# Between layers 2 and 3: order of conditional waits, of loads and of one transpose

**Profiler page.** One profiled execution on the slowest core, in us unless ns is written; L12 is line 12 of the kernel. 1 busy time (PEld: TensorE's weight loads), 2 busy tenths in 40 slices (PEclk: granted clock), 3 DMA queues, 4 the chain that ended last, 5 costly groups with the idle time before them and its releaser, 6 DMA issues.

```text
span 2325.6 us, 41472 instructions
## 1 busy us (share of the span) xinstructions
PE 2298.1 (99%) x12066; PEld 1989.4 (86%) x12067; DVE 1024.5 (44%) x1945; ACT 650.2 (28%) x1001; POOL 664.7 (29%) x585
## 2 busy tenths in 40 slices
PE   8999999999999999999999999999999989999999
PEld 7788888888888888888888888888888879999998
DVE  6754333333332233333321111111211149999998
ACT  3432222122222222221222212212222224444443
POOL 2202111111111111111153150424200027777775
PEclk9999999999999999999999999999999999999999
DMA  5722333333222233333265464555444459999996
GB/s 186 224 73 79 88 87 87 87 92 92 78 78 78 61 90 87 87 87 88 92 191 165 126 186 122 154 158 157 120 121 120 123 165 316 317 317 318 317 317 236
DMA packets 311280, 346.96 MB, mean 149 GB/s; under 512 B 158211, under 2 KB 214596, under 8 KB 311236
## 3 DMA queue, kind: packets, MB, share of 16 engines
q1 hardware_dynamic: 107108, 210.90, 29.5%
q10 hardware_dynamic: 198496, 118.26, 17.5%
q0 software_dynamic: 5632, 17.24, 2.3%
HBM read 225.22 MB, written 121.08 MB: 149 GB/s over the span
## 4 chain that ended last, share of the span: by engine, by line
PE 97%; DMA 1%; DVE 1%; issue 0%; ACT 0%; ACTq 0%; SPq 0%; DVEq 0%; POOL 0%; POOLq 0%
PE pair L1757 12%; PE pair L1759 11%; PE pair L1758 11%; PE pair L1997 10%; PE pair L1944 10%; PE pair L1946 10%; PE pair L1945 10%; PE pair L1804 4%; PE pair L2002 4%; PE pair L1861 3%; PE pair L1773 2%; PE pair L1775 2%; PE pair L1774 2%; PE pair L1988 2%; PE pair L1809 2%; PE pair L1971 1%
## 5 line engine op out<-in xcount | busy, mean ns | idle before, releaser
L1944 PE MATMUL pair<-w,x_hi 128*128 x1040 | 404.7, 389 | 0.8 <-POOLq L881 0.8
L1945 PE MATMUL pair<-w,x_hi 128*128 x1040 | 404.6, 389 | 0.0
L1946 PE MATMUL pair<-w,x_lo 128*128 x1040 | 404.6, 389 | 0.0
L1757 PE MATMUL pair<-x_hi,m_hi 128*128 128x512 f32 x1024 | 404.1, 395 | 0.0
L1759 PE MATMUL pair<-x_hi,m_lo 128*128 128x512 f32 x1024 | 399.4, 390 | 0.0
L1758 PE MATMUL pair<-x_lo,m_hi 128*128 128x512 f32 x1024 | 399.2, 390 | 0.0
L957 ACT ACTIVATE x_out<-pair,b 128x512 f32<-128x512 f32 x128 | 88.2, 689 | 511.0 <-PE pair L1861 511.0
L1944 PEld LDWEIGHTS pair<-w,x_hi 128*128 128x128 f32 x1040 | 195.2, 188 | 41.6 <-issue 1.2
L1647 DVE TENSOR_TENSOR x_lo<-x_raw,x_hi 128x1024 fp32r<-128x1024 f32 x65 | 86.7, 1334 | 325.6 <-ACT x_hi L1050 325.6
L1946 PEld LDWEIGHTS pair<-w,x_lo 128*128 128x128 f32 x1040 | 195.2, 188 | 40.6
L1945 PEld LDWEIGHTS pair<-w,x_hi 128*128 128x128 f32 x1040 | 195.2, 188 | 40.5
(11 more groups left out here) (337 smaller groups left out, 4125.9 us busy)
## 6 DMA issues: line engine op xcount, KB each, us to landing
x_raw<-x_dram SPq DMA_DIRECT2D x132, 256.0 KB, 3.4
x_dram<-x_out ACTq DMA_DIRECT2D x260, 128.0 KB, 3.4
x_raw<-xt_dram SPq DMA_DIRECT2D x64, 512.0 KB, 5.9
x_dram<-x_out ACTq DMA_DIRECT2D x128, 256.0 KB, 2.6
out_dram<-out_sb ACTq DMA_DIRECT2D x64, 512.0 KB, 5.9
x_sb<-x_dram SPq DMA_DIRECT2D x62, 512.0 KB, 7.2
t_raw<-kpad_dram SPq DMA_DIRECT2D x64, 384.0 KB, 4.2
t_raw<-kpad_dram SPq DMA_DIRECT2D x64, 320.0 KB, 6.0
```

The lines of the kernel that those rows point to most:

```text
L1757: pe.matmul(out, w_hi, v_hi, start=start, stop=False)
L1944: pe.matmul(out, slot_hi[:, k, :], hi, start=(k == 0), stop=False)
L1945: pe.matmul(out, slot_hi[:, k, :], lo, start=False, stop=False)
L1946: last = pe.matmul(out, slot_lo[:, k, :], hi, start=False, stop=(k == KB - 1))
```

**Old kernel.**

- time, median of 3 runs: 2326.92 us (2326.76 to 2329.44)
- the profiled execution: time, span: 2327.14 us, 2325.6 us
- TensorE busy: 2298.1 us (99% of the span)
- TensorE matmuls of layer 2 (L1944): 1040, at 16 a slot: 65 slots
- TensorE's waits around the change: 4.2 (L2008), 0.7 and 0.2 (L2017), 2.0 (L1971), 2.8 us (L1988)
- the rest of TensorE's waits, longest: 8.1 us at L1773, between the stages before layer 2
- GpSimd's subtraction t_lo (L901): 64 times, mean 3238 ns
- VectorE's subtraction d_lo of channel 1 (L1725, 128x256): 0.42 us, no GpSimd instruction beside it
- four transposes of a channel on TensorE (L1971): 0.60 us at 1913.13, 0.66 us at 1917.57
- last matmul of layer 2, first transpose of layer 3: starts 1893.45, 1898.04 us
- last diagonal(0, 1), last diagonal(1, 1) group: starts 1910.29, 1914.78 us, 0.8 us each

**Computes.**

```python
def layer2(x, weight, adapter_ids):          # x: (128, 64, 1024), weight: (8, 1024, 1024)
    w = weight[adapter_ids]                  # one expert per sequence
    return jnp.einsum('bsi,boi->bso', x, w)

def layer3(u, log_dt, C, log_A_real, A_imag, D, length):
    K = _get_kernel(log_dt, C, log_A_real, A_imag, Lq)      # (64, 1024)
    y = irfft(rfft(u, n=2*Lq) * rfft(K, n=2*Lq)[None], n=2*Lq)[..., :Lq]
    y = y + u * D[:, None]
    mask = jnp.arange(Lq)[None, :] < length[:, None]
    return y * mask[:, None, :]

x = x + layer2(x, L2_cond_weight, itok_B_3_7)
x = x + layer3(x, ..., itok_B_78_3631)
```

**Modification.** SyncE asks for the optional slots from the last down, both for the left and the right stores. It issues the load of all of channel 2's `x_sb` between the two remaining half loads of channels 0 and 1; channel 2's Toeplitz strip and channel 3's `x_sb` now come ahead of channel 2's `xt_raw` (four transfers, L652). On TensorE the transposes of channel 2 stand ahead of channel 1's `square` and `middle` instead of behind them.

```diff
                 def wait_for_stores(stored, each):
                     for n in range(2):
                         sp.wait_ge(stored[n], each * (FULL // 2 + 1))
-                    for s in range(FULL, SLOTS):
+                    for s in reversed(range(FULL, SLOTS)):
                         with sp.If(taken > s):
                             sp.wait_ge(stored[s % 2], each * (s // 2 + 2))
...
                 for h in range(2):
                     load_xt(h, h)
-                for h in range(2):
-                    load_half(h, slice(HALF, D), x3_loaded[h])
-                for n in range(XS):
-                    if n > 0:
+                load_half(0, slice(HALF, D), x3_loaded[0])
+                load_channel(2, 2)
+                load_half(1, slice(HALF, D), x3_loaded[1])
+                load_t(2, 0)
+                load_channel(3, 3)
+                load_xt(2, 0)
+                for n in range(1, XS):
+                    if n > 1:
                         load_t(n + 1, (n + 1) % 2)
-                    load_channel(n + 2, (n + 2) % XS)
+                        load_channel(n + 2, (n + 2) % XS)
                     load_xt(n + 2, n % 2)
...
                 diagonal(0, 1, False).then_inc(y_done, 1)
+                turn(2, 2, 1)
                 square(1)
                 middle(1)
-                turn(2, 2, 1)
                 pe.wait_ge(u_ready, 3)
```

**Effect.** New time over old: 1.0016, so close to no change.

The changed kernel takes 2331.1 us (median of 20 runs) against 2327.1 us for the kernel before (20 runs): a ratio of 1.0016, 95% interval 1.0010 to 1.0022. It is slower by some 4 us, where about 4 us less were forecast. The profiled execution has a span of 2328.9 us, against 2325.6 us.

A forecast was written before the change was run, and what follows sets the result against it. TensorE bounds the kernel; only its waits between the layers, 9.9 us, can go. Terms of 3.0 us (conditions and convolution start) and 1.1 us (clock) sum to about 4.1 us: 2322.8 us, range 2320.5 to 2325.8.

The forecast's parts named there:

- The arrival of xt_raw: Channel 2's xt_raw, landing at 1912.87 before, may come no earlier; convolution at 1917.5 to 1918.6, 2.4 to 3.5 us gained.
- The conditions (0.4 us): Between last left store and next load, three false conditions asked beforehand: about 0.4 us goes, everything behind comes earlier.
- The strip as releaser: GpSimd's split of channel 2 waits for the strip, not the named TensorE line; issued about 5 us earlier, runs 1911 to 1916.
- d_lo is short again: Ahead of channel 2's convolution: with GpSimd's split earlier, d_lo needs 0.42 us again instead of 3.31 beside t_lo.
- The clock: Clock may hold with waits half as long: 1.3 us from 24 matmuls, 0.9 from six before; little over even odds, worth 1.1.
- The other side: xt_raw behind 1.2 MB more lands some 2 us late, d_lo meets channel 3's t_lo, waits 3.3 us: 2328 us.

**Why the prediction was wrong.**

**The cause.** The new order puts channel 2's Toeplitz strip and channel 3's x_sb, 1.25 MB, ahead of channel 2's xt_raw on SyncE's queue. xt_raw then lands late: its transpose starts at 1915.85 us instead of 1912.89, after VectorE has waited 4.78 us for it. So `d_lo`, the last part that VectorE makes of channel 2, comes just as GpSimd begins `t_lo` of channel 3's strip, beside which it takes 3.37 us instead of 0.4. The convolution of channel 2 starts 3.00 us later than before, and its first 24 matmuls, which begin at the lower clock, take 0.26 us more. The step of the prediction that failed is the arrival of xt_raw, which it left where it was. Both links are shown. With the old order of the loads alone put back, the kernel took 2326.89 us against 2327.1 before; with only the order of the loads changed, 2331.61 us. With GpSimd held until d_lo was done and xt_raw as late as ever, d_lo took 0.40 us and the kernel 2327.36 us. With channel 3's load alone put behind xt_raw, it took 2324.45 us.

**The conditions (0.4 us).** The prediction had 0.4 us go between the last store of layer 2's left half and the first load, with everything behind it as much earlier. The load did come earlier: SyncE issued it 3.92 us after ScalarE's first left store of the last slot, against 4.38 before, though 4.13 with the loads alone changed. TensorE's wait ahead of layer 3's first transposes fell from 4.2 to 3.2 us, but it was 3.5 us with the conditions left as they were, so most of that fall need not be theirs. The step left out what stands behind it. The diagonals wait for ScalarE's u_hi, which in the changed kernel began at 1898.61, 1.24 us after the end of the transposes and 1.01 us after ScalarE had issued layer 2's last stores; that wait grew from 0.7 to 1.9 us. Before, those stores were issued by 1897.97 and u_hi began at 1899.19; with the same 1.01 us it could have begun at 1898.98, so by this estimate ScalarE left 0.2 us to gain. By the code ScalarE, too, asks false conditions behind its last store, and the change left these alone; their price no run shows. From the start of layer 2's last matmul to that of channel 2's convolution it was 27.59 us before, and 27.44 us with conditions and transposes changed alone: no gain that the time shows.

**The strip as releaser.** The prediction took the strip's load, and not the TensorE line that the profile named, for what GpSimd's split waited for. Right: with the strip issued 5 us earlier GpSimd started 2.7 us earlier, and the releaser named is then the strip's transfer. The split was to run from 1911 and began at 1912.92.

**The arrival of xt_raw.** This is the term that failed. For the start of channel 2's convolution, 2.4 to 3.5 us earlier, the sum took the old landing of xt_raw, 1912.87, as it was, though the text said that more bytes stood ahead. It landed at 1915.82, and d_lo, the convolution and the span all came some 3 us later. The transfers fill the engines from 1905 to 1915 us at 298 GB/s, and at that rate 1.25 MB are 4.2 us. Measured at the same moment of issue, 1.25 MB cost 4.49 us (1911.36 to 1915.85), and 0.52 MB of them 1.80 us. The page of the Trainium skill "DMA: Bandwidth & Descriptors", section "Queues, rings and completion order", says that each DMA engine consumes descriptors in the order of its ring. The runs agree: with the same bytes and xt_raw put first, its transpose began at 1911.07.

**d_lo is short again.** The prediction had d_lo fall from 3.3 us to 0.4 once GpSimd's split ran earlier. That held only for the collision that was looked at, with channel 2's `t_lo`. GpSimd, freed earlier, went on to channel 3's split at 1918.64, and the late d_lo ran into that one. "SBUF — State Buffer" of the Trainium skill, section "SBUF: two separate sides", says that a VectorE instruction with two SBUF inputs and a GpSimd instruction that reads SBUF exclude each other for the whole instruction. The trace agrees: d_lo began 0.37 us after `t_lo` and ended 0.28 us after it.

**The clock.** It was to hold behind waits half as long, at a little over even odds, worth 1.1 us. It fell: around waits of 4.80 and 3.14 us TensorE was granted 0.50 from 1920 to 1925, the lower of its two levels, and the 24 matmuls took 5.30 us. The waits had grown, not halved, so the changed kernel doesn't test the step. Nor did the clock hold where the waits shrank, with channel 3's load behind xt_raw (one wait of 3.03 us ahead of the convolution): the six matmuls ahead took 1.58 us, as at the lower clock, and only the 24 gained, 4.03 us instead of 5.04. That this 1 us is near the 1.1 of the sum is luck: the sum weighed 2.2 us by its odds. The length of the waits is not all that counts, either: with GpSimd held, behind one wait of 5.37 us, the 24 took 4.39 us. In both of these runs channel 3's transposes ran right up to the convolution; why the clock rose sooner there stays open.

**The other side.** The sentence on how it could end slower had the mechanism word for word: xt_raw some 2 us late, d_lo beside channel 3's `t_lo`. It gave 2328 us without the working, a time above its own range, which ended at 2325.8. By its own figures d_lo, which before ran from 1917.46, would end 2 us later, or 1.6 with the 0.4 of the conditions, which makes 2328.5 to 2329 us. Measured against the kernel before, xt_raw and d_lo came 2.96 and 3.00 us late: the lateness was sized too small by 1 us. The chance of 0.03 stood for a loss of over 0.2%; the measured loss is 0.16%.

**What to carry to other kernels.**

When a load is moved ahead on a queue that is full, reckon that every load it passes comes later by its bytes over the measured rate, as here (4.2 us reckoned, 4.49 measured), and follow each of them to the wait that ends last. And when an instruction of one engine holds up another's, freeing that engine earlier may only move the collision: look for its next instruction, and check where the delayed one falls against it. Here 1.8 us of lateness more or less decided between a loss of 4.0 us and a gain of 2.6 us.

**What the runs showed of the hardware that was not expected.**

- GpSimd's `t_hi`, with one SBUF input, also meets d_lo: with channel 2's xt_raw loaded ahead of the strip and of channel 3's x_sb, d_lo began 0.27 us after a `t_hi` and took 1.57 us instead of 0.4, and that `t_hi` took 1.57 us where the 64 of the kernel before took 1.39 in the mean.
- VectorE's instructions that read PSUM ran at their usual length beside `t_lo`: with GpSimd's split of channel 3 held until d_lo was done, a masked copy at 1923.22 took 0.73 us, with `t_lo` at work from 1922.64 to 1925.87; the same copy took 0.70 us at 1918.45 with GpSimd idle.
